# Mixer loop with four decay and mask buffers, expert-sum steps moved beside the projection, W_out scaled on GpSimd, and a twelve-deep gather ring in the tail

**Trace summary.** How to read it: one execution, slowest core, us unless ns; L and a number is a source line. 1 busy time by engine, 2 the same in 40 slices (tenths; PEclk the granted TensorE clock), 3 DMA queues, 4 the chain that set the end, 5 groups by cost and what they waited for, 6 DMA issues and landing times. The chain is left out here.

```text
span 4376.1 us, 84335 instructions
## 1 busy us (share of the span) xinstructions
PE 3600.0 (82%) x33462; PEld 2423.8 (55%) x33462; DVE 2805.3 (64%) x7569; ACT 1461.0 (33%) x3917; POOL 1516.4 (35%) x1460
## 2 busy tenths in 40 slices
PE   6779999888787889897778889987778789987676
PEld 3444487784443377794443368776444357876111
DVE  4652534266777767666768667756787676757665
ACT  3431433224431433233541333322542333322222
POOL 2101211013446433232437243321446353322776
PEclk9979989898888979898889878988989888988655
DMA  4121000143346423244437322343435532344887
GB/s 143 45 78 58 20 3 2 73 147 123 109 129 225 135 59 96 98 159 155 131 109 234 125 87 75 115 143 132 149 116 183 178 105 78 87 163 172 293 289 260
DMA packets 105894, 556.04 MB, mean 127 GB/s; under 512 B 19600, under 2 KB 19984, under 8 KB 97936
## 3 DMA queue, kind: packets, MB, share of 16 engines
q0 software_dynamic: 81920, 402.72, 29.5%
q1 hardware_dynamic: 20976, 143.08, 8.6%
q10 hardware_dynamic: 2592, 4.72, 0.3%
HBM read 541.54 MB, written 8.91 MB: 126 GB/s over the span
## 5 line engine op out<-in xcount | busy, mean ns | idle before, releaser
L2003 POOL DMA_INDIRECT ring<-experts_dram,idx x1024 | 1058.2, 1033 | 1556.6 <-DVE xr L2067 1194.2
L2067 DVE SCALAR_TENSOR_TENSOR xr<-ring,sum_w,xr 128x512 f32<-128x512 f32 x778 | 596.7, 767 | 102.9 <-ACT sum_w L2030 95.5
L2040 DVE CUSTOM_DVE_ANT_0 ring<-ring,ht 128x256 f32<-128x256 f32 x1024 | 472.9, 463 | 199.7 <-DMA ring<-experts_dram,idx 177.7
L686 ACT ACTIVATE s_pre<-bank,s_ncs 128x128 f32<-128x128 f32 x1024 | 286.9, 374 | 317.9 <-PE bank L521 174.2
L1213 PE MATMUL bank<-g_work 64*64 64x64 f32 x9728 | 330.3, 223 | 5.6 <-issue 5.5
L2137 PE MATMUL bank<-ring,xT 128*128 128x512 f32 x246 | 236.6, 1068 | 119.4 <-ACT xT L2150 119.1
L1213 PEld LDWEIGHTS bank<-g_work 64*64 64x64 f32 x9728 | 318.9, 138 | 14.9 <-issue 13.2
L765 DVE TENSOR_TENSOR s_cv<-s_pre,s_g 128x512 f32<-128x512 f32 x256 | 215.4, 865 | 145.8 <-ACT s_pre L686 145.7
L1360 ACT COPY g_work<-bank 128x512 f32<-128x512 f32 x288 | 156.2, 588 | 380.3 <-PE bank L1213 380.3
L532 PE MATMUL bank<-s_cv,s_xd 128*32 128x128 f32 x2048 | 121.4, 316 | 127.7 <-DVE s_cv L765 127.4
L2137 PEld LDWEIGHTS bank<-ring,xT 128*128 128x128 f32 x246 | 58.6, 295 | 296.0 <-ACT xT L2150 294.9
(11 more groups left out here) (340 smaller groups left out, 6981.7 us busy)
## 6 DMA issues: line engine op xcount, KB each, us to landing
ring<-experts_dram,idx POOLq DMA_INDIRECT x1024, 4.5
slotA<-w_xbc_dram SPq DMA_DIRECT2D x5, 2560.0 KB, 9.1
slotB<-w_z_dram SPq DMA_DIRECT2D x5, 2048.0 KB, 13.6
slotC<-w_o_dram SPq DMA_DIRECT2D x5, 2048.0 KB, 18.0
slotA<-w_qkv_dram SPq DMA_DIRECT2D x4, 2048.0 KB, 8.9
slotB<-w_qkv_dram SPq DMA_DIRECT2D x4, 2048.0 KB, 15.0
slotC<-w_z_dram SPq DMA_DIRECT2D x4, 2048.0 KB, 9.2
slotA<-w_o_dram SPq DMA_DIRECT2D x4, 2048.0 KB, 8.8
```

The costliest lines, as they stand in the source:

```text
L686: ins = A(lb[:, n % 2, i, :], bank[n % 2][:, i * P:(i + 1) * P], ACT.Exp, bias=ncs[:, t, h:h + 1])
L2003: self.nc.gpsimd.indirect_dma_start(out=self.s.rows[:, n % EBUF, i, :], out_offset=None, in_=self.d["experts"], in_offset=bass.IndirectOff ...
L2040: self.nc.vector.tensor_tensor_reduce(out=down, in0=down, in1=self.m.ht[:, t, :], scale=1.0, scalar=0.0, op0=ALU.mult, op1=ALU.add, accum_ ...
L2067: self.nc.vector.scalar_tensor_tensor(x, self.s.rows[:, n % EBUF, i, DP:], self.s.w[:, n % EBUF, i:i + 1], x, ALU.mult, ALU.add).then_inc( ...
```

**Starting point.**

| | before |
|---|---|
| median of 3 runs | 4381.44 us (4369.49 to 4382.13) |
| the profiled execution's own time | 4377.87 us |
| its span | 4376.1 us |
| PE busy | 3600.0 us (82%) |
| DVE busy | 2805.3 us (64%) |
| ACT busy | 1461.0 us (33%) |
| POOL busy | 1516.4 us (35%) |
| mean granted TensorE clock | 0.857 |

**Computes.**

```python
# mixer, per chunk of 128 tokens, 64 heads of 16
l_mat = jnp.exp(_segsum(a_blk))                       # decays, masked lower triangle
y_diag = jnp.einsum('bclhn,bcshn,bhcls,bcshp->bclhp', c_blk, b_blk, l_mat, x_blk)
...
y = y * jax.nn.silu(z)
y = y * jax.lax.rsqrt(jnp.mean(y * y, axis=-1, keepdims=True) + EPS) * norm_w
return y @ W_out + b_out
# experts, 64 rows of each table per token
de = down_embed[indices]
ue = up_embed[indices]
z = act(jnp.einsum('btd,bthkd->bthk', h, de) * jax.nn.softmax(sc, axis=-1))
out = jnp.einsum('bthk,bthkd->btd', z, ue)
```

**Change tried.** In the mixer, the decays get four buffers instead of two and the masked products four instead of three. PE runs the products of group g minus 3 instead of g minus 2. The three expert-sum steps of a turn that stood after groups 3 (two steps) and 6 (one step) now all stand after group 1, and ACT squares the previous turn after one group instead of two. The scaling of W_out by the norm's weights (eight pieces of 128x512) goes from ACT, ahead of the loop, to POOL, in turn 0. PE turns the first x tiles before it waits for the B matrix's copy and other inputs. In `last_sum` the gathers use a ring of twelve steps: the old four slots and eight made of the weight slots and `x`, which are no longer needed; semaphores are released ahead of it so that each slot has its own.

```diff
-MIX_TOP, MIX_OUT, MIX_NORM = 1, 2, 1
+MIX_TOP, MIX_OUT = 1, 3
...
+    LB, MB, LAG = 4, 4, 3
...
-        lb = pre_y[:, 0:2 * GH * P].rearrange("p (n h l) -> p n h l", n=2, h=GH)
+        lb = pre_y[:, 0:LB * GH * P].rearrange("p (n h l) -> p n h l", n=LB, h=GH)
...
-        mb = cv[:, 0:3, :].rearrange("p a (h l) -> p a h l", h=GH)
+        mb = cv[:, 0:MB, :].rearrange("p a (h l) -> p a h l", h=GH)
...
                     for g in range(2, NG0):
                         decays(t, g)
-                        diag(t, g - 2)
+                        if g >= LAG:
+                            diag(t, g - LAG)
...
-                    diag(t, NG0 - 2)
-                    diag(t, NG0 - 1)
+                    for g in range(NG0 - LAG, NG0):
+                        diag(t, g)
...
-                act.wait_ge(sem("next_o_in"), 16)
-                act.sem_clear(sem("next_o_in"))
-                for k in range(INNER_T):
-                    ins = A(w_o[:, k, :], w_o[:, k, :], ACT.Copy, scale=col(m, "nw0", k))
-                ins.then_inc(sem("s_wo"), 1)
...
-                        if g == 2 and t >= 1:
+                        if g == 1 and t >= 1:
                             square(t - 1)
                         act.wait_ge(sem("s_l_mm"), n + 1)
-                        if n >= 2:
-                            act.wait_ge(sem("s_m"), n - 1)
+                        if n >= LB:
+                            act.wait_ge(sem("s_m"), n - LB + 1)
...
                         dve.wait_ge(sem("s_l"), n + 1)
-                        if n >= 3:
-                            dve.wait_ge(sem("s_diag"), n - 2)
+                        if n >= MB:
+                            dve.wait_ge(sem("s_diag"), n - MB + 1)
...
+                        if g == 1 and t >= 1:
+                            beside.dve(dve, MIX_OUT)
                         if g == 3 and t >= 1:
-                            beside.dve(dve, MIX_OUT)
                             residual(t - 1)
                         if g == 6 and t >= 1:
-                            beside.dve(dve, MIX_NORM)
                             normed(t - 1)
...
+                    if t == 0:
+                        pool.wait_ge(sem("next_o_in"), 16)
+                        pool.sem_clear(sem("next_o_in"))
+                        for k in range(INNER_T):
+                            ins = g.tensor_scalar(w_o[:, k, :], w_o[:, k, :], col(m, "nw0", k), None, ALU.mult)
+                        ins.then_inc(sem("s_wo"), 1)
...
-def last_sum(nc, s, m, sem):
+def last_sum(nc, d, s, m, sem):
...
+    DEEP, FRESH = 12, s.first + EBUF
...
+    def rows(n):
+        if n >= FRESH and (n - FRESH) % DEEP < len(more):
+            return more[(n - FRESH) % DEEP]
+        return s.s.rows[:, n % EBUF, :, :]
...
-            for n in range(s.first, STEPS - EBUF):
-                pool.wait_ge(sem("t_add"), n - s.first + 1)
-                pool.wait_ge(sem("t_part"), n - s.first + 1)
-                s.gather(n + EBUF)
+            for n in range(FRESH, STEPS):
...
+                if n - DEEP >= s.first:
+                    pool.wait_ge(sem("t_add"), n - DEEP - s.first + 1)
+                    pool.wait_ge(sem("t_part"), n - DEEP - s.first + 1)
+                t, g = s.at(n)
+                for i in range(EG):
+                    nc.gpsimd.indirect_dma_start(
+                        out=rows(n)[:, i, :], out_offset=None, in_=d["experts"],
+                        in_offset=bass.IndirectOffsetOnAxis(ap=m.idx[:, t, g.start + i:g.start + i + 1], axis=0)
+                    ).then_inc(landed(n), 16)
```

More of the change, by code:

```diff
@@ L65 @@
 MIX_SCAN = sum(MIX_PAIR) + MIX_LAST
-MIX_STEPS = MIX_SCAN + NT * (MIX_TOP + len(MIX_GROUPS)) + (NT - 1) * (MIX_OUT + MIX_NORM)
+MIX_STEPS = MIX_SCAN + NT * (MIX_TOP + len(MIX_GROUPS)) + (NT - 1) * MIX_OUT
 DELTA_CONV, DELTA_Z = 1, 1
@@ L122, in program @@
         sems, made = {}, {}
-        first = ctx.enter_context(ExitStack())
+        first, stages = ctx.enter_context(ExitStack()), ctx.enter_context(ExitStack())
+        owner = [ctx]
         def sem(name):
             if name not in sems:
-                sems[name] = (first if name.startswith("q_") else ctx).enter_context(nc.semaphore(name))
+                stack = first if name.startswith("q_") else ctx if name.startswith("t_in") else owner[0]
+                sems[name] = stack.enter_context(nc.semaphore(name))
             return sems[name]
@@ L188, in program @@
         once = set(sems)
+        owner[0] = stages
         def batch(b, beside, before):
@@ L208, in program @@
             batch(b, before, before)
-        last_sum(nc, ExpertSum(nc, d, BATCH - 1, out, m, sem, (), NEW_STEPS, STEPS, "t"), m, sem)
+        stages.close()
+        for name in [n for n in sems if n not in once and not n.startswith("t_in")]:
+            del sems[name]
+        owner[0] = ctx
+        last_sum(nc, d, ExpertSum(nc, d, BATCH - 1, out, m, sem, (), NEW_STEPS, STEPS, "t"), m, sem)
 def col(m, name, i):
@@ L403, in mixer @@
     bank = m.bank
+    LB, MB, LAG = 4, 4, 3
     with ExitStack() as st:
-        pre_y = sb("s_pre", [P, 4 * (TAPS - 1 + SEQ)], F32, st)
-        pre = pre_y[:].rearrange("p (c t) -> p c t", c=4)
-        lb = pre_y[:, 0:2 * GH * P].rearrange("p (n h l) -> p n h l", n=2, h=GH)
-        y = pre_y[:, 2 * GH * P:2 * GH * P + INNER]
+        pre_y = sb("s_pre", [P, LB * GH * P + INNER], F32, st)
+        pre = pre_y[:, 0:4 * (TAPS - 1 + SEQ)].rearrange("p (c t) -> p c t", c=4)
+        lb = pre_y[:, 0:LB * GH * P].rearrange("p (n h l) -> p n h l", n=LB, h=GH)
+        y = pre_y[:, LB * GH * P:]
         cv = sb("s_cv", [P, 4, SEQ], F32, st)
@@ L497, in _ @@
                 mm.then_inc(sem("s_btok_mm"), 1)
[L498 to L502, removed]
                 def turn_x(t, r):
@@ L532, in diag @@
                         mm = nc.tensor.matmul(bank[2 + k // 4][32 * i:32 * i + 32, k % 4 * P:(k % 4 + 1) * P],
-                                              xd_flat[:, at:at + 32], mb[:, n % 3, i, :],
+                                              xd_flat[:, at:at + 32], mb[:, n % MB, i, :],
                                               start=False, stop=(g % 2 == 1), skip_group_check=True)
@@ L551, in project @@
                     mm.then_inc(sem("s_ss"), 1)
+                pe.wait_ge(sem("s_csT"), 1)
                 turn_x(0, 0)
                 turn_x(0, 1)
+                pe.wait_ge(sem("s_btok"), 1)
+                pe.wait_ge(sem("s_cs_used"), 1)
+                pe.wait_ge(sem("s_z"), INNER_T)
+                pe.wait_ge(sem("s_dt_used"), 1)
                 for t in range(NT):
@@ L679, in _ @@
                         n = t * NG0 + g
-                        if g == 2 and t >= 1:
+                        if g == 1 and t >= 1:
                             square(t - 1)
                         act.wait_ge(sem("s_l_mm"), n + 1)
-                        if n >= 2:
-                            act.wait_ge(sem("s_m"), n - 1)
+                        if n >= LB:
+                            act.wait_ge(sem("s_m"), n - LB + 1)
                         for i, h in enumerate(mixer_heads(g)):
-                            ins = A(lb[:, n % 2, i, :], bank[n % 2][:, i * P:(i + 1) * P], ACT.Exp, bias=ncs[:, t, h:h + 1])
+                            ins = A(lb[:, n % LB, i, :], bank[n % 2][:, i * P:(i + 1) * P], ACT.Exp, bias=ncs[:, t, h:h + 1])
                         ins.then_inc(sem("s_l"), 1)
@@ L689, in _ @@
                             beside.act(act, 1)
+                        if g == 1 and t >= 1:
+                            beside.act(act, MIX_OUT)
                         if g == 3 and t >= 1:
                             inverse(t - 1)
-                            beside.act(act, MIX_OUT)
                         if g == 6 and t >= 1:
                             spread(t - 1)
-                            beside.act(act, MIX_NORM)
                         if g in (7, 9) and t < NT - 1:
@@ L762, in _ @@
                         dve.wait_ge(sem("s_l"), n + 1)
-                        if n >= 3:
-                            dve.wait_ge(sem("s_diag"), n - 2)
-                        V.tensor_tensor(mb[:, n % 3, :, :], lb[:, n % 2, :, :], over(gb[:, t, :], GH), ALU.mult).then_inc(sem("s_m"), 1)
+                        if n >= MB:
+                            dve.wait_ge(sem("s_diag"), n - MB + 1)
+                        V.tensor_tensor(mb[:, n % MB, :, :], lb[:, n % LB, :, :], over(gb[:, t, :], GH), ALU.mult).then_inc(sem("s_m"), 1)
                         if g in MIX_GROUPS:
                             beside.dve(dve, 1)
+                        if g == 1 and t >= 1:
+                            beside.dve(dve, MIX_OUT)
                         if g == 3 and t >= 1:
-                            beside.dve(dve, MIX_OUT)
                             residual(t - 1)
                         if g == 6 and t >= 1:
-                            beside.dve(dve, MIX_NORM)
                             normed(t - 1)
@@ L824, in _ @@
```

(49 more changed lines are left out.)

**Forecast.** The prediction took DVE as the mixer loop's busiest engine, running dry at each turn's top, and POOL's gather issue as setting the tail once slot waits go. It summed 4381 - 50 - 5 - 20 = 4306 us, range 4262 to 4346.

**After the run.** The kernel now needs 2.6% less time.

| | before | after |
|---|---|---|
| median of five runs each | 4372.34 us (4369.49 to 4382.13) | 4263.38 us (4234.69 to 4273.34) |
| ratio, 95% interval | | 0.9737 (0.9716 to 0.9759) |
| the profiled execution's own time and span | 4377.87, 4376.1 us | 4234.69, 4232.6 us |
| PE, DVE, ACT, POOL busy | 3600.0, 2805.3, 1461.0, 1516.4 us | 3535.9, 2824.7, 1436.5, 1571.7 us |
| mean granted TensorE clock | 0.857 | 0.876 |

The kernel is 2.6% faster. The profiled execution after is the fastest of its five, 28.7 us under their median, so the difference of the two profiles has to be read by stage.

What follows compares the result with a forecast made beforehand.

Steps and rivals of the forecast that it cites:

- The four buffers and the longer lag: Mixer loop: deeper decay and mask buffers and the longer lag add about 5 us, as DVE has few other waits.
- The work moved beside the projection: Mixer loop, each turn's top: three moved steps fill DVE's 6.63 us hole; 72 us at most, 50 counted.
- W_out's scaling: Leaving ACT ahead of the loop saves a few us a batch; some 9 us on POOL stretches DVE multiplies; taken to cancel.
- The tail: Tail gathers: twelve slots remove the slot wait, 2.70 to 2.50 us a step, about 24 us over 119 steps; 20 counted.
- The feared case: GpSimd's scaling blocks DVE, delays gathers 10 us or more a batch; tail stays DMA-bound; about 4400 us; slower given 0.03.

Runs made afterwards that it cites:

- run 33: Not a label: the sentence says that over the whole run, 33 mask products lay inside a scaling piece.

**Why the prediction was wrong in size, though right in direction.**

**What was measured.** The change took the kernel from 4372.34 to 4263.38 us, a ratio of 0.9737 (0.9716 to 0.9759). The forecast was a gain of 75 us, to 4306. The main cause of the gain is the mixer's loop, where DVE no longer waits for ACT's decays: over the four batches the loop fell from 802.6 to 739.3 us, and in batch 1 DVE's waits for the decays fell from 32.2 to 7.1 us. It takes both parts of the change, the moved work and the deeper ring (buffers and lag): alone they save 31 and 34 us of the loop, together 78. The stretch ahead of the loop gave 28.5 us, the tail 21.4.

**The four buffers and the longer lag: the step that failed.** The prediction gave them 5 us, "as DVE has few other waits". With two decay buffers, three mask buffers and a lag of two put back, the changed kernel took 4311.75 us and its loops 786.4: they are worth 47 us on top of the moved steps, 34 without them. The waits were there to be read: before, DVE waited 32.2 us for ACT in batch 1's loop, and the three holes at the turns' tops are 19.6 of that, so 12.6 us a batch were small waits; and ACT waited 29.2 us for DVE besides. With the steps moved and the old buffers, DVE's small waits are 17.9 us in 25 waits. Taken first, the two further decay buffers give 17.8 us; the fourth mask buffer and the lag give the other 29.3. The likely reason for the second part is that PE works in the order of its queue, where a product that waits for a mask stands ahead of the next decays: without them ACT waited 48.8 us for PE's decays in batch 1's loop, with them 34.4. Mask buffer and lag were not tried apart.

**The work moved beside the projection: right in kind, and right in size by luck.** The prediction counted 50 us, 12.5 a batch, because each turn's top leaves DVE idle for 6.3 to 6.6 us behind PE's projection and sum of squares. With the old places put back in the changed kernel the loops took 783.4 us, so the move is worth 44.1 there (31.3 with the old buffers), and DVE's waits for ACT in batch 1's loop were again 20.1 us, the three holes. But 24.1 of the 44.1 us come from batch 0, which has no expert steps: pieces of the rounding of the weights moved there. DVE's waits for ACT fell in it from 49.8 to 23.4 us and its busy time stayed at 127 to 128. In batches 1 to 3 the expert steps gave 5.9, 7.2 and 6.9 us, about half of what was counted. Their waits fell by 13 to 15 us, but DVE's busy time rose by 8 to 9 for the same work (in batch 1 from 149.4 to 158.3), since the moved steps run while POOL does its 128x1024 products and DVE's own instructions are stretched by them. The prediction had this stretching only for the mask product beside POOL.

**W_out's scaling: gain and loss were taken to cancel, and don't.** ACT's eight copies took 5.0 us at the one place where PE had nothing else, and PE stood 6.8 us behind ACT; with the scaling back on ACT the stretch ahead of the loop rose by 22.8 us over the four batches. The loss was smaller: 5 us in the loops, or 8 by the first turns, where the scaling runs, though the eight pieces took 14.94 us on POOL where the prediction had 9. The net is some 15 to 18 us by the stages, and 12 by the medians (4275.22 against 4263.38). A further 5.7 us ahead of the loop are put down to PE's turning the x tiles before the waits for B's copy and others, for which the prediction had no term.

**The tail: the size right, the price of a step not quite.** A gain of 20 us was forecast from 2.70 us a step against 2.50 for ungated gathers. The new tail alone in the kernel before took 318.6 us instead of 339.7. The steps came at 2.56 us with DMA busy 0.90, which is 16.7 us from the first gather to the last; the other 4.4 us are the first gather's earlier start, which the prediction didn't have.

**The feared case**, POOL's scaling that blocks DVE and holds up the gathers for 10 us or more a batch, happened in a small way. In the loops of batches 1 to 3 DVE waited 2.4, 1.7 and 1.3 us for rows, and not at all with the scaling on ACT, and in batch 1 its busy time was 158.3 us against 155.4. All of that is far below the gain.

```profile
DVE ring L2048 <- DMA ring<-experts_dram,idx: 2.4, 1, 2.4
```

**The sum.** Against 50 + 5 + 0 + 20 the runs show 78 for moved work and buffers together less 9 to 15 (the loop with old buffers, lag and place took that much longer than the two kernels with W_out on ACT), 23 and 6 ahead of the loop, and 21 in the tail: 113 to 119 us, where the medians give 109. So the loop as a whole came near its 55 us, with 63, because the underrated buffers stand against the scaling's cost and the overrated expert steps; 28.5 of the 34 us by which the total was underrated lie ahead of the loop, where the forecast had nothing.

**What to carry to other kernels.**

Between three engines that pass tiles in a ring, don't read only the longest wait: divide the total by kind. A few long waits are a matter of order (move work into them), many short ones in both directions between two engines are a matter of depth (buffers, lag), and here either cure alone gave about two fifths of the 78 us that the two gave together. When a term is multiplied by the number of batches, check that every batch does that work: batch 0 did something else here, and gave over half of the term. Work in front of an in-order queue costs what the queue's next engine waits: five microseconds of scaling on an engine that was 33% busy were on the path because PE had nothing else at that point. When work is moved into a hole, look at what the other engines run there: it can take longer than it did at its old place.

**What the runs showed of the hardware that was not expected.**

DVE instructions with two operands in SBUF can stand still while POOL runs a TENSOR_TENSOR. At the turn's top after the change the 128x256 dot product lasted 2.56 us beside POOL's 1.95 us product, against 0.42 us alone; the 128x2 product L2068 lasted 2.09 us beside L826, and the reciprocal just ahead of it, which has one operand, 0.15 us. The Trainium skill, in "SBUF — State Buffer", section "Who interferes with whom", states that a DVE instruction with two SBUF inputs contends with a GpSimd instruction that reads SBUF, while one with at most one SBUF input, outside the 2-port modes, does not; by that rule, the trace agrees on both instructions.

It is not the same for every POOL operation. During POOL's scaling of W_out (one tile and a column) mask products mostly took their usual length:

```profile
1040.33 14.94 POOL L831 TENSOR_SCALAR slotC<-slotC,cols 128x512 f32<-128x512 f32 x8
```
```profile
1044.87 0.69 DVE L767 TENSOR_TENSOR s_cv<-s_pre,s_g 128x512 f32<-128x512 f32 x1 [1.09 <-ACT s_pre L688]
1047.12 0.69 DVE L767 TENSOR_TENSOR s_cv<-s_pre,s_g 128x512 f32<-128x512 f32 x1 [1.56 <-ACT s_pre L688]
```

Over the whole run 33 mask products lay inside a scaling piece and took 0.68 to 1.18 us, with a median of 0.69, and ten dot products 0.41 to 0.42; the 128x2 product L2068 took 0.36 to 0.56 there, against 0.16 alone. So two operands in SBUF beside a POOL instruction that reads SBUF do not settle how long the DVE instruction lasts: here the dot product was stretched sixfold beside the one kind and not at all beside the other. The pieces of the scaling took between 1.56 and 2.67 us each, so POOL may have been the side that waited; no run here settles that.

TensorE's granted clock rose with the buffers. Its mean in batch 1's loop was 0.85 before, 0.90 after, 0.86 with the old buffers and 0.90 with the old place of the steps. PE's total idle time doesn't explain it: 48.8 of 200.0 us with the old buffers and 49.5 of 195.6 with the old place. The executions of the changed kernel, which took 4234.69 to 4273.34 us, had clocks from 0.876 to 0.869 in the order of their times. How much of the loop's gain is fewer waits and how much the faster matmuls was not separated: PE's busy time in that loop fell by 6.7 us (151.98 to 145.27).
